# The last products of an attention block: the token-major W_o product first, and turns of the identity in TensorE's waits

## What was changed

TensorE computes the token-major W_o product first, tile by tile, each with a semaphore of its own, and the transposed one behind it in PSUM bank OV; VectorE adds the token-major tiles and takes their statistics ahead of the two additions to x3T, and aggregates the statistics behind those. At three places TensorE runs four transposes of the identity into PSUM bank 1, which nothing reads.

```diff
+IDLE_TURNS = 4
...
         finish(0, lambda t: ff_first[:, t, :])
 
-        dve.wait_ge(wo_ok, 1)
+        for t in range(2):
+            dve.wait_ge(wo_ok, t + 1)
+            dve.tensor_tensor(xo[:, 2 + t, :], ps[:, TB + t, t * D:(t + 1) * D], xo[:, 2 + t, :], ALU.add).then_inc(x3_ok, 1)
+        dve.wait_ge(x3_ok, 2)
+        for j in range(2, 4):
+            dve.bn_stats(st[:, CLOSE, j, :], xo[:, j, :]).then_inc(stats, 1)
+        dve.wait_ge(wo_ok, 3)
         for t in range(2):
             to = x3T[:, :, QB + t * P:QB + (t + 1) * P]
-            dve.tensor_tensor(to, ps[:, TB, :].rearrange("p (c t) -> p c t", c=KC)[:, :, t * P:(t + 1) * P], to,
+            dve.tensor_tensor(to, ps[:, OV, :].rearrange("p (c t) -> p c t", c=KC)[:, :, t * P:(t + 1) * P], to,
                               ALU.add).then_inc(x3_ok, 1)
-        dve.wait_ge(wo_ok, 2)
-        dve.tensor_tensor(xo[:, 2:4, :], ps[:, TB + 1, :].rearrange("p (t d) -> p t d", t=2), xo[:, 2:4, :], ALU.add).then_inc(x3_ok, 1)
-        dve.wait_ge(x3_ok, 3)
-        statistics(CLOSE, lambda j: xo[:, j, :], range(2, 4), CLOSE * GT + 2)
+        aggregate(CLOSE, range(2, 4), CLOSE * GT + 2)
         finish(1, lambda t: ps[:, MB + t, t * D:(t + 1) * D])
...
+        def idle_turns():
+            for _ in range(IDLE_TURNS):
+                pe.transpose(ps[:, 1, 0:P], ident[:, :], ident[:, :])
+
         for s in range(len(STEPS) - PV_LAG, len(STEPS)):
             weigh(s)
+        idle_turns()
         bank_of_maxima(("back", len(BLOCKS) - 1))
+        idle_turns()
...
         transposes(0, 1, lambda j: vals[:, j, :], range(KC - 1, KC)).then_inc(c_tr, 1)
+        idle_turns()
         pe.wait_ge(c_sb, 1)
+        for t in range(2):
+            token_major(2 + t, TB + t, ctxT, wo, range(KC - 1, KC)).then_inc(wo_ok, 1)
         for c in range(KC):
-            last = pe.matmul(ps[:, TB, c * QB:(c + 1) * QB], wo[:, KC - 1, c * P:(c + 1) * P], ctxT[:, KC - 1, QB:],
+            last = pe.matmul(ps[:, OV, c * QB:(c + 1) * QB], wo[:, KC - 1, c * P:(c + 1) * P], ctxT[:, KC - 1, QB:],
                              start=True, stop=True)
         last.then_inc(wo_ok, 1)
-        for j in range(2, 4):
-            last = token_major(j, TB + 1, ctxT, wo, range(KC - 1, KC))
-        last.then_inc(wo_ok, 1)
-        for j in range(2, 4):
-            pe.wait_ge(x3_ok, j - 1)
-            token_major(j, MB + j % 2, x3T, weff).then_inc(ff_ok, 1)
+        for t in range(2):
+            pe.wait_ge(x3_ok, 3 + t)
+            token_major(2 + t, MB + t, x3T, weff).then_inc(ff_ok, 1)
```

## The program it belongs to

```python
def _L0_ffn_ref(x, weight, disha):
    result = jnp.einsum('bsd,od->bso', x, weight)
    pooled = x.reshape(*x.shape[:-1], x.shape[-1] // r, r).sum(axis=-2)
    return result + pooled @ disha
x = L0_attn_a_x
x = x + _L0_attn_a_ref(_layernorm(x, axis=-1), ...)       # linear attention
x = x + _L0_ffn_ref(_layernorm(x, axis=-1), ...)
x = x + _L0_attn_b_ref(_layernorm(x, axis=-1), ...)       # causal softmax attention, 16 heads, ends in ctx @ wo_w + wo_b
x = x + _L0_ffn_ref(_layernorm(x, axis=-1), ...)
return x
```

## Baseline

| what | value |
|---|---|
| time, median of 3 runs (lowest to highest) | 262.6 us (261.61 to 262.64) |
| time of the profiled execution | 262.69 us |
| span of its slowest core (core 7) | 260.8 us |
| spans of the eight cores | 258.0 to 260.8 us |
| TensorE, VectorE, ScalarE busy | 90%, 64%, 51% |
| last weighing ends (TensorE) | 248.90 us |
| turn back / turn into ctxT (TensorE), starts | 249.50 us / 250.53 us |
| TensorE idle before the two turns and before W_o | 0.63, 0.63, 0.57 us |
| ctxT written (ScalarE), end | 251.50 us |
| two bn_stats / two bn_aggr / root / reciprocal | 0.77, 0.26, 0.31, 0.18 us |
| last instruction of VectorE ends | 258.26 us |

### Profiler output for the unedited kernel

How to read it: one execution, slowest core, us unless ns; L and a number is a source line. 1 busy time by engine, 2 the same in 40 slices (tenths; PEclk the granted TensorE clock), 3 DMA queues, 4 the chain that set the end, 5 groups by cost and what they waited for, 6 DMA issues and landing times.

```text
span 260.8 us, 6616 instructions; the slowest of 8 cores (258.0 to 260.8 us)
## 1 busy us (share of the span) xinstructions
PE 233.6 (90%) x2561; PEld 156.9 (60%) x2561; DVE 168.2 (64%) x433; ACT 133.0 (51%) x219; POOL 79.1 (30%) x104
## 2 busy tenths in 40 slices
PE   0999999999899997787899889999999999889964
PEld 0897588888577774644455455655555655556542
DVE  3631331879547996347899999979989977052134
ACT  3684130123663746722537443585677577734730
POOL 4001000000041557947898523362221212211200
PEclk9999999999999999799999999999999999999979
DMA  6999960000001927504513433000000000000011
GB/s 153 282 287 289 289 277 8 12 0 3 1 0 25 225 54 190 113 3 113 157 39 101 117 94 93 16 3 0 3 3 3 3 3 3 3 1 0 4 43 40
DMA packets 21121, 19.89 MB, mean 76 GB/s; under 512 B 8034, under 2 KB 20066, under 8 KB 20962
## 3 DMA queue, kind: packets, MB, share of 16 engines
q1 hardware_dynamic: 21018, 19.45, 27.2%
q10 hardware_dynamic: 72, 0.00, 0.0%
HBM read 10.37 MB, written 0.52 MB: 42 GB/s over the span
## 4 chain that ended last, share of the span: by engine, by line
PE 64%; DVE 21%; ACT 7%; issue 4%; DMA 1%; POOL 1%; POOLq 0%; DVEq 0%; ACTq 0%
PE ps L939 12%; PE ps L1065 11%; PE ps L1019 10%; DVE pm L773 9%; PE ps L1081 8%; PE ps L1091 5%; PE ps L921 4%; PE ps L1144 3%; PE ps L1105 3%; ACT region_p L642 2%; DVE region_p L738 2%; PE ps L992 1%; DVE ps L770 1%; DVE region_p L750 1%; PE ps L998 1%
## 5 line engine op out<-in xcount | busy, mean ns | idle before, releaser
L642 ACT ACTIVATE region_p<-ps 128x1024 f32<-128x1024 f32 (+3 forms) x96 | 69.2, 773 | 46.6 <-PE ps L1065 46.5
L773 DVE TENSOR_REDUCE pm<-ps 128x1 f32<-128x512 f32 (+2 forms) x128 | 76.2, 632 | 15.7 <-PE ps L1019 13.1
L1019 PE MATMUL ps<-region_k,qst 96*32 96x512 bf16 (+3 forms) x640 | 49.1, 353 | 8.3 <-DVE pm L773 6.7
L445 POOL TENSOR_TENSOR region_p<-region_p,seen 128x128 int32<-128x128 int32 x64 | 28.5, 455 | 77.2 <-ACT region_p L642 77.1
L1065 PE MATMUL ps<-qst,region_k 98*128 98x256 bf16 (+7 forms) x384 | 38.6, 242 | 1.4 <-ACT region_p L642 1.0
L1081 PE MATMUL ps<-region_p,vu 128*17 128x256 f32 (+7 forms) x768 | 38.4, 317 | 0.5 <-ACT region_p L642 0.4
L1065 PEld LDWEIGHTS ps<-qst,region_k 98*128 98x128 bf16 x384 | 29.2, 97 | 13.3 <-ACT region_p L642 6.4
L1019 PEld LDWEIGHTS ps<-region_k,qst 96*32 96x32 bf16 x640 | 14.3, 94 | 26.5 <-DVE pm L773 15.8
L1081 PEld LDWEIGHTS ps<-region_p,vu 128*17 128x17 f32 x768 | 20.0, 97 | 15.5 <-issue 1.6
L398 POOL TENSOR_TENSOR region_p<-region_p,region_r 128x1024 f32<-128x1024 f32 x4 | 9.4, 2360 | 44.6 <-ACT region_p L511 44.6
L939 PE MATMUL ps<-wqkvo,region_t 128*128 128x256 f32 x80 | 21.9, 419 | 0.1
(11 more groups left out here) (125 smaller groups left out, 285.3 us busy)
## 6 DMA issues: line engine op xcount, KB each, us to landing
region_k<-hml SPq DMA_DIRECT2D x24, 256.0 KB, 3.2
region_r<-in_rope SPq DMA_DIRECT2D x1, 2048.0 KB, 14.6
x<-in_x SPq DMA_DIRECT2D x3, 512.0 KB, 8.9
qst<-hml SPq DMA_DIRECT2D x24, 64.0 KB, 2.8
region_k<-in_wvT_a SPq DMA_DIRECT2D x1, 1024.0 KB, 14.2
region_k<-in_wkT_a SPq DMA_DIRECT2D x1, 1024.0 KB, 16.2
region_k<-in_woT_a SPq DMA_DIRECT2D x1, 1024.0 KB, 18.8
region_k<-in_wq_a SPq DMA_DIRECT2D x4, 256.0 KB, 9.1
```

What stands on the lines that cost most here:

```text
L445: pool.tensor_tensor(tile, tile, seen[:, :].unsqueeze(1).to_broadcast([P, HG, OT]), ALU.mult).then_inc(hid_ok, 1)
L642: act.activation(prob[:, s % SLOTS_P, :, off:], ps[:, bank:bank + 2, :].rearrange("p b (h t) -> p (b h) t", t=QB)[:, :, off:], ACT.Exp, sc ...
L773: dve.tensor_reduce(to, bank[:, 0:keys], AX.X, ALU.max).then_inc(mx_done, 1)
L1019: last = pe.matmul(ps[h * COLS:(h + 1) * COLS, bank, 0:keys], qst[0:KROWS, u * HG + h, (j * GT + a) * OT:(j * GT + a + 1) * OT], kst[0:KRO ...
```

## Expected

TensorE's clock and the order of the last products were taken as the bound; ctxT to end falls from 6.8 to 5.1 us, called 1.6 less, cut to 1.4: 261.2 us, 8 in 10 between 260.4 and 262.5.

## On the chip

New time over old: 0.9939, so faster.

The change made the kernel 0.6% faster: 261.08 us (median of 9 runs) against 262.64 us for the kernel before (9 runs), ratio 0.9939 with a 95% interval of 0.9919 to 0.9959. A second comparison in another batch of runs gave 0.9947 (0.9917 to 0.9978). The ratios leave disturbed executions out and the medians do not, and a ratio is not the quotient of the two medians beside it.

The account below looks back on a forecast made before the run.

Parts of the forecast that it names:

- The clock falls in the waits and would stay up with the turns: TensorE before and during the W_o products: clock at 0.50, back at 1.00 only after 255 us; with turns, 1.00 throughout.
- The turns cost hardly any delay: Three TensorE waits of about 0.6 us: four identity turns issue in about 0.55 us, so hardly any delay.
- A new order takes the transposed product out of the way of the statistics: Last W_o products: the transposed one, 2.08 us, no longer precedes the token-major one and its statistics; no separate gain given.
- The sum: From ctxT ready to the last step: 6.8 us before, 5.1 us after at full clock, stated as 1.6 us less.
- 0.2 us taken off for delays by the turns and a clock not fully held: Allowance on the whole gain: 1.6 us reduced to 1.4 us, giving 261.2 us.
- The way to the other side: FFN at half clock, about 3.9 us instead of 1.9, behind a longer x3T wait; end at 262.9 us; slower given 0.04.

## Review

### Why the time fell, and where the prediction was right and wrong

The main cause is the clock of TensorE, and the turns of the identity alone bring the gain. At the end of the kernel TensorE waits three times for about 0.6 us on short steps of VectorE and ScalarE; in the kernel before its granted clock then falls to half (0.50, which is 1.2 GHz) just when the two W_o products come, and they take 2.08 and 1.61 us on the slowest core. With four turns in each wait the clock stays at 1.00 (2.4 GHz) and the products take 1.13 and 1.03 us. With the turns alone, in the old order, the kernel ran at 0.9945 of the time before (0.9917 to 0.9973); with the new order alone it ran at 1.0000 (0.9972 to 1.0028); with both, the same batch gave 0.9947 (0.9917 to 0.9978).

- *The clock falls in the waits and would stay up with the turns.* Right: 1.00 on all eight cores until the last product, with the whole change and with the turns alone. The low stretch itself was read too roughly. On the slowest core of the kernel before, the clock was still at 1.00 in the first two waits, fell between 251 and 252 us (mean 0.58 in that microsecond), and was back between 254 and 255 us (mean 0.72), not only after 255.
- *The turns cost hardly any delay.* Right. From the end of the last weighing to ctxT it took 2.61 to 2.63 us before and 2.61 to 2.62 us after.
- *A new order takes the transposed product out of the way of the statistics.* True as a movement, but the prediction named it beside the clock as one of two effects, without a price of its own, and as a benefit it failed. At full clock the two orders end alike: 5.29 us from ctxT to VectorE's last instruction with the turns in the old order, 5.32 us in the new one. The new order brings the reciprocal of the statistics forward, from 4.38 to 3.77 us after ctxT, but it puts the FFN back, which ends at 4.80 us instead of 3.77, since its operand x3T is now added behind the statistics. The last steps need both. In the old order they wait for the statistics and run as a pair (0.88 us); in the new one they wait for the FFN, and one step of 0.48 us is left behind it.
- *The sum: 6.8 us from ctxT to the end falls to 5.1 us, 1.6 us less.* The two figures as given differ by 1.7 us, and the terms were slightly short. The first addition started 0.79 us after ctxT, not 0.6; the two additions took 0.86 us, not 0.8; the FFN started at 2.81 us, not 2.65, and ended at 4.80, not 4.65; the last step ended at 5.32, not 5.1. So the stretch fell by 1.45 us (6.77 to 5.32) on the slowest core, not by 1.6.
- *0.2 us taken off for delays by the turns and a clock not fully held.* Neither came. The forecast with this allowance came close (261.2 us foretold, 261.08 measured; 1.4 us less foretold, 1.45 us measured in the stretch) because the allowance stood in for the terms that were too short, a coincidence of two small errors.
- *The way to the other side: the fall of the clock is only put off and strikes the FFN behind its later start.* It did not happen with the turns. It is real all the same: with the new order and no turns, one core of eight had the FFN's eight instructions at half clock, 3.78 us (about 3.9 foretold) instead of 1.99, and its stretch from ctxT to the end was 7.92 us, longer than any of the kernel before (6.13 to 6.98).

What stays open: whether fewer than twelve turns would do, and which of the three waits matters most, was not tried. At half clock the new order does save a little. From the end of the second W_o product to VectorE's last instruction it took 3.03 us on seven of eight cores with the new order alone, against 3.24 us on all eight cores of the kernel before. These 0.2 us are too little for the time to show (1.0000, 0.9972 to 1.0028), and the eighth core, with its FFN at half clock, took 4.82 us there. At full clock the same part takes 3.28 us in the new order and 3.24 us in the old.

### What to carry to other kernels

Look at the granted clock in the very stretch that ends the kernel, not at its mean over the span: here the mean was 0.987, and the products that set the end still ran at half speed. Where TensorE has short waits ahead of products on the chain, work without a use that fits into the waits and writes where nobody reads can bring more than a new order of the work, as it did here; it must be short enough that the true work behind it is not put off. When a change reorders two legs that meet again, compare the ends of both: bringing one forward by 0.6 us is worth nothing when it puts the other back by 1.0.

### What the runs showed of the hardware

The tail became the same on every core. Before, it ranged from 6.13 to 6.98 us on eight cores that do the same work, after from 5.32 to 5.33: the spread came from the moment at which the clock fell and rose again, which differs between cores. Before, the clock fell about 0.3 us ahead of ctxT on three cores and 0.1 to 1.1 us behind it on the five others, and the second W_o product ended 2.88 to 3.73 us after ctxT; VectorE's last instruction ended 3.24 us behind that product on every one of the eight. With the turns alone the product ended 2.05 us after ctxT on all eight cores, and the 3.24 us behind it stayed.

Turns of the identity in fp32 kept the clock up here: with twelve of them it stayed at 1.00 until the last product on all eight cores, and without them it fell to 0.50 on all eight. The Trainium skill, on the page TensorE: Matmul & The Clock Gate, Part 4, says that the full clock does not engage for the transpose mode, which does not count as busy in the same way. By that, the clock should have fallen with the turns alone if they ran in that mode; it stayed at 1.00 on all eight cores, and the measurement decides for this case. The rows name these turns MATMUL and do not show a mode. All that is shown is that they hold a clock that is already full; whether they would raise it from half was not tried.

The same page of the Trainium skill, TensorE: Matmul & The Clock Gate, says in Part 1 that the clock gate has two levels, half when TensorE has been idle and full when it has been busy. The trace agrees on the levels, 0.50 and 1.00. Before the fall, though, TensorE of the slowest core had not been idle throughout: it had been busy for 0.41 and 0.44 us of two successive microseconds.

Cores that do the same work also reach this stretch about 3 us apart: the last weighing ended between 246.22 and 249.00 us before, and between 246.24 and 249.22 us after. Cores 3, 6 and 7 of the kernel before, the last to arrive (248.66 us and later), had a mean clock of 0.83 from 100 to 110 us, where the five others had 1.00. The change does not touch that: after it the last to arrive were cores 2, 3 and 7 (248.65 us and later), and they were the only ones with such a fall in the middle of the kernel. Part of the scatter of the slowest core's time lies there.
